# Sharing the long filter's taps among four engines, starting the state scan from direct loads, and centring layer norms by a matmul

### What does this kernel compute?

```python
x = x + delta_attention(layernorm(x))   # block 1
x = x + channel_mix(layernorm(x))       # block 2
x = x + mamba_and_fft(layernorm(x))     # block 3
x = x + experts(layernorm(x))           # block 4

# block 1: per head of 32 channels
q, k, v = silu(conv4(x @ Wq)), silu(conv4(x @ Wk)), silu(conv4(x @ Wv))
A   = tril(kb @ k.T, -1)                # in chunks of 32 tokens
inv = solve_triangular(eye + A, eye)
u, w = inv @ v, inv @ kb                # then a scan over the 16 chunks
local_short = causal_conv(v, 5 taps)
local_long  = causal_conv(v, 64 taps)
# gate: softmax over (short, long, delta, v) from their statistics, norm, @ Wo

# block 3: forward and backward branch, 256 channels, 16 states
delta = softplus(dt_proj(x_dbl[:64]) + b);  dA = exp(delta * A);  dBu = delta * B * x
h[t]  = dA[t] * h[t-1] + dBu[t];            y = sum_n h * C + D * x
# and: 2-D FFT of x, 5-tap conv over 512 channels, silu, inverse FFT, |.|, norm
```

### What does the change do?

1. **Layer norm.** TensorE multiplies by (identity minus 1/128), loaded from HBM, where it multiplied by 1/128; VectorE's subtraction of the mean falls away and ScalarE squares straight from PSUM. Five places use it.
2. **Taps.** Of the long filter's 64 taps, 44 stay on TensorE (11 groups, 4 of them at the end of the inputs stage, none between the levels), 4 go to VectorE in the inputs stage, and for 16 ScalarE multiplies and GpSimd adds. The v projection comes before q and k; the 16 shifted copies of v are issued ahead of the large loads, which move to a function of their own behind them. The constants' work is placed 44 to 62 nominal us later.
3. **Levels.** The identity is put into PSUM by a bf16 matmul and the level masks contain it, so VectorE has one operation a half instead of two; the copy of X goes to ScalarE, the mask of A to GpSimd.
4. **Projections of block 3.** The bf16 splits move from VectorE and GpSimd to TensorE and ScalarE, all eight shifted sums of the spectra go to GpSimd, and the order is by need; the first two convolution units (40 matmul instructions) leave this stage for the scan. The first four row loads read SBUF directly, with no store to HBM ahead of them.
5. **Scan.** Two tiles share one VectorE multiply (128x1024), eight pairs of row buffers instead of six, four h buffers; the plan of side work keeps a budget for each engine and places each piece after what it needs; the power sum goes from GpSimd to TensorE.

```diff
-    nc.tensor.matmul(m.ps[banks[0]][:, :], m.ones, x, start=True, stop=True).then_inc(S["ln_mean"], 1)
+    nc.tensor.matmul(m.ps[banks[0]][:, :], m.center, x, start=True, stop=True).then_inc(S["ln_centred"], 1)
...
-    nc.vector.tensor_tensor(m.s(scr[0]), x, m.ps[banks[0]][:, :], ALU.subtract).then_inc(S["ln_centred"], 1)
...
-    nc.vector.tensor_tensor(h, m.s(scr[0]), m.s(scr[2]), ALU.mult).then_inc(S["h_ready"], 1)
+    nc.vector.tensor_tensor(h, m.ps[banks[0]][:, :], m.s(scr[2]), ALU.mult).then_inc(S["h_ready"], 1)
...
-FIR_GROUPS = FIR_L // SHIFTS
-FIR_BETWEEN = {"gram": 5}
-GROUPS_BETWEEN = {"z": (0, 1, 2), "y": (0, 1, 2), "xr": 2, "axr": 2, "wu": 3, "kwu": 3}
+V_TAPS, G_TAPS = 4, 16
+FIR_GROUPS = (FIR_L - V_TAPS - G_TAPS) // SHIFTS
+PRODUCTS = 4
+TAPS_BETWEEN = {"gram": 4, "copied": (3, 3, 2), "xr": 2, "wu": 2}
+GROUPS_BETWEEN = {"inputs": 4, "z": (0, 0, 0), "y": (0, 0, 0), "xr": 1, "axr": 1, "wu": 2, "kwu": 3}
...
+        yield 24
+        long_taps(nc, pe, m, GROUPS_BETWEEN["inputs"], m.marks["taps_done"])
...
+        load_later(sp, m, d)
...
-                link(nc.vector.tensor_tensor(ch(m.s(WST)[:, gc]), ch(m.ps[Z_PS[g]][:, gc]), gmask(f"level{s}"), ALU.mult))
-                nc.vector.tensor_tensor(ch(m.s(ZST)[:, gc]), ch(m.s(WST)[:, gc]), gmask("ident_st"), ALU.add).then_inc(S["z_plus"], 1)
+                nc.vector.tensor_tensor(ch(m.s(ZST)[:, gc]), ch(m.ps[Z_PS[g]][:, gc]), gmask(f"level{s}"), ALU.mult).then_inc(S["z_plus"], 1)
...
-                if s < LEVELS[-1]:
-                    nc.vector.tensor_copy(m.s(XST)[:, gc], m.ps[Y_PS[g]][:, gc]).then_inc(S["x"], 1)
+                if i < len(LEVELS) - 1:
+                    v.wait_ge(S["x_copied"], 2 * i + g + 1)
...
+        def tap_products(k):                                  # ScalarE
+            for j in range(multiplied[0], multiplied[0] + k):
+                tap = FIR_L - V_TAPS - 1 - j
...
+                if j >= PRODUCTS:
+                    a.wait_ge(m.marks["tap_sums"], j - PRODUCTS + 1)
+                nc.scalar.activation(m.s(FIR_PRODUCT + j % PRODUCTS), tap_input(m, FIR_L, tap), ACT.Copy, scale=m.W("fir_l")[:, tap:tap + 1]).then_inc(m.marks["tap_products"], 1)
...
+        for j in range(G_TAPS):                               # GpSimd
+            g_.wait_ge(m.marks["tap_products"], j + 1)
...
+            nc.gpsimd.tensor_tensor(total, total, m.s(FIR_PRODUCT + j % PRODUCTS), ALU.add).then_inc(m.marks["tap_sums"], 1)
...
+    src = m.work[32 * b:32 * b + 32, at:at + 2, :].rearrange("p a n -> p (a n)") if q < 4 else m.rows[i, 32 * b:32 * b + 32, :]
...
-        for part, bank in zip(("odd", "even"), UNIT_PS):
-            ps = conv_products(m, 0, part)
...
-    EARLY = 2
-    order = [x for i in range(CONV + EARLY, CHAN) for x in cut(i, 5)]
+    order = [x for i in range(CONV, CHAN) for x in cut(i, 5)]
...
-    SPECTRAL_END = 52
+    SPECTRAL_END = 48
...
-            nc.vector.tensor_tensor(dbu_of(i), m.s(pair_of(i)[1]), m.ps[B_PS[i // GROUP % 2]][:, :], ALU.mult).then_inc(S["dbu"], 1)
+            nc.vector.tensor_tensor(both(*C_DBU[j % 2]), both(*slots), m.ps[B_PS[2 * j // GROUP % 2]][:, :].unsqueeze(1).to_broadcast([128, 2, L]), ALU.mult).then_inc(S["dbu"], 1)
```

More of the change, by code:

```diff
@@ L466, in raw_taps, with tap_input, long_taps @@
     return m.work[:, TAP_W, 0:4 * FIR_L].rearrange("p (q k) -> p q k", q=4)
+def tap_input(m, n, k):
+    vp = m.work[:, VS:VS + 2, :].rearrange("p a n -> p (a n)")
+    return vp[:, 64 - (n - 1) + k:64 - (n - 1) + k + L]
+def long_taps(nc, pe, m, k, done):
+    if k and not m.fir_groups:
+        pe.wait_ge(m.marks["tap_weights"], 4)
+        pe.wait_ge(m.loads["shifted"], 16 * 4 * SHIFTS)
+    for j in range(m.fir_groups, m.fir_groups + k):
+        back = SHIFTS * (FIR_L // SHIFTS - 1 - j)
+        for q in range(4):
+            last = nc.tensor.matmul(m.ps[FIR_PS][32 * q:32 * q + 32, :], stacked_taps(m)[:, q, j, :], shifted_values(m)[:, q, REACH - back:REACH - back + L],
+                                    start=(j == 0), stop=(j == FIR_GROUPS - 1))
+    m.fir_groups += k
+    if k and m.fir_groups == FIR_GROUPS:
+        last.then_inc(done, 1)
 def st_over_chunks(mask):
@@ L500, in tensor @@
         pe.wait_ge(S["h_ready"], 1)
-        for p in range(3):
-            pe.wait_ge(S["qkvw"], p + 1)
+        for i, p in enumerate((2, 0, 1)):
+            pe.wait_ge(S["qkvw"], i + 1)
             for j in range(4):
@@ L608, in l0_delta @@
     low, high = m.T("row_low")[:, 0:1], m.T("row_high")[:, 0:1]
-    FIR_PS = 6
-    tap_input = lambda n, k: vp[:, 64 - (n - 1) + k:64 - (n - 1) + k + L]
+    eye, eye_st = m.eye[:, 0:128], m.eye[:, 128:160].unsqueeze(1).to_broadcast([128, GRP, 32])
     def tensor(pe, S):
         yield 0
[L614 to L628, removed]
+        taps = lambda k: long_taps(nc, pe, m, k, m.marks["taps_done"])
         def by_head(out, slot, n, rhs):
@@ new lines, in dt, with parts @@
+                nc.tensor.matmul(m.ps[DT_PS[i]][:, :], m.W("dtproj")[:, 128 * i:128 * i + 128], m.s(C_T + 8 + e), start=True, stop=True).then_inc(S["dt"], 1)
+        def parts(e):
+            rows, bank = m.T("ident")[0:32, 0:32], m.ps[PART_PS[e]][0:32, :]
+            for j in range(1, 3):
+                pe.wait_ge(S["split"], 3 * e + j)
+                nc.tensor.matmul(bank, rows, m.s(C_T + 8 + e)[0:32, :], start=True, stop=False)
+                nc.tensor.matmul(bank, minus[0:32 * j, :], pc[0:32 * j, e, :], start=False, stop=True).then_inc(S["part"], 1)
@@ L1099, in scalar @@
+        spectrum(0)
+        x_dbl(0)
+        spectrum(1)
+        pe.wait_ge(S["xz_used"], 4)
+        dt(0)
+        parts(0)
+        spectrum(2)
+        x_dbl(1)
+        spectrum(3)
+        dt(1)
+        parts(1)
     def scalar(a, S):
@@ L1274, in l1_core @@
     closes = lambda x: x[2] == len(products(x[0]))
-    LEAVE, FINISH = 1, 3
-    def operands(unit, first, end):
-        kind = units[unit][0]
-        free = [("unit_out", unit - 1, unit - 2, LEAVE + 1)] if first == 0 else []
-        if kind == "chan":
-            return free + [("xc", end, 2 * end - 1, FINISH + 3)]
-        if kind == "time":
-            return free + [("unit_out", CHAN + end, CHAN + end - 1, LEAVE + 2)]
-        return free
-    cost = lambda x: (x[2] - x[1]) * width[units[x[0]][0]]
-    total, spent, ended, todo = sum(map(cost, order)), 0, {u_: -1 for u_ in range(EARLY)}, list(order)
-    SPECTRAL_END = 52
-    plan = []
-    for i in range(TILE_COUNT):
-        plan.append([])
-        share = total * min(1, (i + 1) / SPECTRAL_END)
-        while todo and spent + cost(todo[0]) / 2 <= share and all(ended.get(u_, i) + lag <= i for _, _, u_, lag in operands(*todo[0])):
-            x = todo.pop(0)
-            plan[-1].append(x)
-            spent += cost(x)
-            if closes(x):
-                ended[x[0]] = i
-    assert not todo, (todo, plan[-1])
-    LAST = TILE_COUNT + FINISH
-    ends = [[u_ for u_ in range(len(units)) if ended[u_] == i] for i in range(TILE_COUNT)] + [[] for _ in range(LAST)]
-    ends[0] = list(range(EARLY)) + ends[0]
-    squared = [ended[TIME + 4 * k + 3] + FINISH for k in range(2)]
-    POWER, MAG, STATS, RSTD, RATE, OUT, PROJ = (1, 2, 3, 4, 5, 6, 7)
-    step = lambda what, k: squared[k] + what
-    assert step(PROJ, 1) < TILE_COUNT, squared
+    cost = lambda x: (x[2] - x[1]) * width[units[x[0]][0]]
+    SPECTRAL_END = 48
     HALF_SUM = TILE_COUNT // 2 + 6
@@ L1312, in l1_core, with operands @@
     stat = lambda what, k: area[:, 8 * what + k:8 * what + k + 1]
-    evens = lambda i, kinds: [x for x in ends[i] if i >= 0 and units[x][0] in kinds and units[x][2] == "even"] if i >= 0 else []
+    c_copied = lambda i: i % GROUP == 2 and i // GROUP + 1 < GROUPS
+    def operands(unit, first, end):
+        kind = units[unit][0]
+        free = [("leave", unit - 2)] if first == 0 and unit >= 2 else []
+        return free + {"conv": [], "chan": [("xc", end - 1)], "time": [("leave", CHAN + end - 1)]}[kind]
@@ new lines, in plan @@
+    def plan():
+        p2 = range(4)
+        late = lambda kind, p: {"conv": CONV, "time": TIME}[kind] + 2 * p + 1
+        scalar = [[("leave", u_) for u_ in range(len(units))], [(w, p) for p in p2 for w in ("tanh", "gate")], [("square", p) for p in p2],
+                  [(w, k) for k in range(2) for w in ("log", "mag")], [("rstd", k) for k in range(2)], [("branch", k) for k in range(2)]]
+        pool = [[("join", p) for p in range(8)], [("xc", p) for p in p2], [("rates", k) for k in range(2)]]
+        vector, tensor = [[("stats", k) for k in range(2)]], [[("power", k) for k in range(2)], [("project", k) for k in range(2)]]
+        after = {("leave", u_): [("unit", u_)] for u_ in range(len(units))}
+        for p in p2:
+            after[("join", p)], after[("join", 4 + p)] = [("leave", late("conv", p))], [("leave", late("time", p))]
+            after[("tanh", p)], after[("gate", p)], after[("xc", p)] = [("join", p)], [("tanh", p)], [("gate", p)]
```

(89 more changed lines are left out.)

577 lines of the change are left out of this document (299 added, 278 removed).

### Where does the old version spend its time?

How to read it: one execution, slowest core, us unless ns; L and a number is a source line. 1 busy time by engine, 2 the same in 40 slices (tenths; PEclk the granted TensorE clock), 3 DMA queues, 4 the chain that set the end, 5 groups by cost and what they waited for, 6 DMA issues and landing times. The chain is left out here.

```text
span 489.2 us, 7413 instructions; the slowest of 8 cores (484.9 to 489.2 us)
## 1 busy us (share of the span) xinstructions
PE 363.0 (74%) x2916; PEld 200.0 (41%) x2916; DVE 288.0 (59%) x518; ACT 196.5 (40%) x342; POOL 122.2 (25%) x121
## 2 busy tenths in 40 slices
PE   3944479779675678938998897944555597899794
PEld 0423245522421236715646234620122355667562
DVE  2057431366831237986898898976723344875573
ACT  3041001233503344536546653556244364545341
POOL 0500000000000004436878875876500000000000
PEclk9997599959855779968888887876565578999898
DMA  8999200000000000096070250300000000000000
GB/s 210 345 324 302 62 4 5 4 2 3 0 0 0 0 1 0 28 257 146 1 172 1 54 119 0 87 1 1 0 0 0 1 1 1 0 1 0 1 12 11
DMA packets 6775, 26.38 MB, mean 54 GB/s; under 512 B 2122, under 2 KB 2378, under 8 KB 6228
## 3 DMA queue, kind: packets, MB, share of 16 engines
q1 hardware_dynamic: 6740, 25.90, 19.2%
HBM read 22.37 MB, written 2.36 MB: 51 GB/s over the span
## 5 line engine op out<-in xcount | busy, mean ns | idle before, releaser
L1559 POOL TENSOR_TENSOR work<-work 128x512 f32<-128x512 f32 x48 | 60.9, 1271 | 33.1 <-DVE work L1502 32.7
L1458 ACT ACTIVATE ps<-work,decay_rates 128x512 f32<-128x512 f32 x64 | 43.4, 685 | 35.7 <-DVE work L1502 17.1
L1372 PE MATMUL ps<-work 128*128 128x263 f32 (+1 forms) x184 | 54.1, 452 | 0.3 <-ACT work L1417 0.3
L1372 PEld LDWEIGHTS ps<-work 128*128 128x128 f32 x184 | 40.9, 226 | 17.3 <-issue 7.9
L1502 DVE TENSOR_TENSOR_SCAN work<-ps,work 128x512 f32<-128x512 f32 x32 | 38.9, 1216 | 11.5 <-issue 10.0
L634 PE MATMUL ps<-work 32*32 32x32 f32 (+1 forms) x1768 | 30.2, 221 | 19.3 <-issue 6.6
L1724 PE MATMUL ps<-work,weights 128*128 128x256 f32 x160 | 41.4, 404 | 2.5 <-DVE work L1766 2.1
L634 PEld LDWEIGHTS ps<-work 32*32 32x32 f32 x1768 | 25.9, 120 | 31.6 <-issue 18.3
L1724 PEld LDWEIGHTS ps<-work,weights 128*128 128x128 f32 x160 | 31.1, 201 | 11.0 <-issue 4.8
L1202 POOL MEMSET work<- 128x4 f32 x1 | 0.1, 103 | 127.9 <-DVEq L250 127.9
L1490 DVE TENSOR_TENSOR work<-work,ps 128x512 f32<-128x512 f32 x43 | 28.4, 661 | 3.1 <-issue 3.1
(11 more groups left out here) (342 smaller groups left out, 647.5 us busy)
## 6 DMA issues: line engine op xcount, KB each, us to landing
work<-scan_rows SPq DMA_DIRECT2D x64, 128.0 KB, 4.2
work<-in_fw_dram SPq DMA_DIRECT2D x1, 5120.0 KB, 27.0
weights<-in_w_dram SPq DMA_DIRECT2D x1, 3263.5 KB, 36.6
scan_rows<-work SPq DMA_DIRECT2D x4, 512.0 KB, 4.3
work<-work SPq DMA_DIRECT2D x16, 71.5 KB, 20.0
work<-in_time_dram SPq DMA_DIRECT2D x1, 1036.0 KB, 41.2
dft_chan_inv<-in_inv_dram SPq DMA_DIRECT2D x1, 1024.0 KB, 44.3
tables<-in_tab_dram SPq DMA_DIRECT2D x1, 781.0 KB, 10.2
```

Of the source, the lines that this page charges most:

```text
L1372: last = nc.tensor.matmul(bank(unit)[:, 0:width[units[unit][0]]], ps[j][0], ps[j][1], start=(j == 0), stop=(j == len(ps) - 1))
L1458: nc.scalar.activation(da_of(i)[:, :], m.s(pair_of(i)[0]), ACT.Exp, scale=m.a_rep[:, c:c + 1]).then_inc(S["da"], 1)
L1559: nc.gpsimd.tensor_tensor(hc(i), h_of(i), m.s(C_CREP + i // GROUP % 2), ALU.mult).then_inc(S["hc"], 1)
```

### What were the times without the change?

| | value |
|---|---|
| median of 3 runs | 490.64 us |
| profiled execution | 491.0 us, span of its slowest core 489.2 us |
| busy in the span: TensorE / VectorE / ScalarE / GpSimd | 74% / 59% / 40% / 25% |
| inputs and delta rule, to the first gate matmuls | about 0 to 105 us |
| block 3: projections, then scan | 176 to 215.6 us, then 215.6 to about 350 us |
| block 4 (second code block) | about 350 to 489 us |
| granted TensorE clock, mean over the slowest core | 0.80 of full speed |

### What was predicted before the run?

The prediction took the levels of the triangular inverse and block 3 as deciding. From 490.6 us it took 17 (delta rule), 3 (layer norms) and 10 (block 3) to reach 460.6, predicting 461 us, range 449 to 473.

### Did it help?

Change in run time: +1.4%.

The changed kernel took 496.05 us (median of 4 runs, 495.68 to 503.35) against 493.44 us for the kernel before beside it: a ratio of 1.0135, with a 95% interval of 1.0069 to 1.0202. The kernel is slower by about 1.3%, where 461 us had been forecast.

The account below looks back on a forecast made before the run.

Parts of the forecast that it names:

- The failed step: Levels of the triangular inverse: 4.5 us a level, about 15 us in all instead of 34.65, so 20 us less.
- The forecast for the delta rule: Delta rule: levels 20 us less, inputs stage about 3 us more, perhaps 2 us saved behind the levels; net 17 us less.
- Four groups in the inputs stage: End of the inputs stage: four filter groups wait for the shifted copies of v and give back about 3 us.
- Fewer groups behind the levels: Behind the levels: fewer filter groups save perhaps 2 us, which a late weight load may cost again.
- Layer norms: Five layer norms: each loses one VectorE pass of about 0.7 us; four lie on the path, 3 us less.
- Block 3: Projections and scan: 9.03 us of TensorE work moves into the scan, first-row waits go, about 6 us back late; net 10 less.
- The named danger, GpSimd's pace: Delta rule: 16 tap sums, 20 us, hold the copy of X; losing the 17 us, plus 12 in the scan, gives about 490.

### Why was the prediction wrong?

**The main cause: the levels of the triangular inverse go at the pace at which TensorE's instructions arrive from memory, and the change both bared that pace and slowed it.** The forecast missed by 35 us (461 against 496), and 20 to 22 of them lie in the delta rule, where the levels are. The levels hold 768 pairs of a 32x32 weight load and a matmul. The instructions come in packets of 16 KB, about 256 at a time, over the same DMA engines that carry the data. TensorE stands still after each 127 or 128 pairs, and goes on 1.3 to 1.5 us after the next packet has landed.

- *Slowed:* the change issues the large loads (10.4 MB, the first of 5,120 KB) from 30.5 us on, behind the shifted copies, so that they flow while the levels run. From 45 to 60 us the DMA engines were 0.96 busy and TensorE got 255 pairs, two packets in 15 us, with gaps of 4.4 to 5.7 us. The new order of loads put alone into the kernel before made that 1.8% slower (496.2 us, ratio 1.0179, interval 1.0098 to 1.0261). With the loads put back ahead of the copies, and the four filter groups moved from the inputs stage behind the levels, the changed kernel took 484.66 us instead of 496.05. Of these 11.4 us, 9.6 were won up to the first gate matmul; the rest, on balance, goes with the clock of the scan, of which more below. Cutting the late loads into small pieces changed little (494.31 us).
- *Bared:* also with quiet queues (share 0.07, in the kernel with the loads early) TensorE got its next 128 pairs or so only every 3.6 to 3.9 us. With the loads early the levels took 30.87 us; with half their small matmuls left out as well they took 19.97 us. That is 3.63 us for each 128 pairs, though TensorE needs about 2.2 us for them even at the slow clock (granted 0.50, 1.2 GHz). Two packets a level are over 7 us a level. The slow clock isn't what sets this pace: with long matmuls between the levels TensorE had a granted clock of 1.00 there, and still started anew every 3.6 us.

**The failed step: "no groups between the levels and one mask operation a half, I estimate 4.5 us a level".** The estimate took the filter groups and VectorE's rounds as what fills a level, and their removal as gain: three levels at about 15 us (three times 4.5 are 13.5) in place of 34.65. The levels went from 34.65 to 38.41 us instead. It left no room even for TensorE's own work: 256 pairs a level at 2.2 us for 128 are 4.3 us at the slow clock, and the clock was at 0.53 over these levels. In the kernel before, the groups of 8 large matmuls (about 1.9 us for 16 instructions) stood largely in time in which TensorE had no small ones to run; taking them out left the time as gaps. The clock differed too: before, with the groups between the levels, the granted clock was 0.94 from 60 to 75 us; after, with TensorE standing still again and again, it was 0.50 from 45 to 80 us. The trace of before could have told of the pace. From 34 to 80 us it has these waits (us in total, times, longest):

```profile
PEld ps L634 <- issue: 14.5, 8, 5.9
...
PE ps L634 <- issue: 4.8, 4, 2.0
```

The forecast for the delta rule, 17 us less, missed by 22: at the first gate the slowest core of the changed kernel was 5.3 us later (2.9 us on the average of all cores, a miss of 20). By stage the 5.3 us are 3.1 more ahead of the Gram products, 2.8 less from there to the levels, 3.8 more in the levels and 1.3 more behind them. Of the miss, 9.6 us came back with the loads early and the groups moved. Another 10.9 came with half the small matmuls left out, but 6.5 of these are what TensorE itself needs for them at the slow clock, so that 4.4 us more are shown to be waits for instructions.

**Four groups in the inputs stage, put at 3 us: right in size, in part by luck.** The first Gram product came 3.1 us later. The groups took 5.34 us after a 2.93 us wait for the copies, 8.3 us in all, but they filled a wait of 5.11 us that TensorE had there before and that the forecast did not count.

**Fewer groups behind the levels, put at 2 us less: it became 1.3 us more.** Seven groups stood there instead of ten. The forecast allowed that the gain might be lost.

**Layer norms, put at 3 us less: too high.** From the first gate to the projections of block 3 the kernel became 0.4 us shorter and behind the scan 0.9. The operation is gone, but at the norm ahead of block 3 the time from the first mean matmul to the projections was 6.0 us before and 6.15 after: its second matmul took 2.08 us at a granted clock of 0.50, where it had taken 1.13 us at 1.00.

**Block 3, put at 10 us less: it became 1.2 us more.** The projections lost 0.7 us. Their 40 matmul instructions left, and the waits for the first rows went, but the splits now lie in series on TensorE and ScalarE, ahead of what VectorE needs (a wait of 4.94 us on TensorE). In the scan TensorE's busy time rose from 112.6 to 124.0 us while VectorE's stayed (115.8 to 116.4), since 32 paired multiplies of 1,221 ns cost nearly what 64 single ones did (39.0 against 42.3 us). From 240 to 280 us and from 300 to 320 us TensorE was full. The scan took 143.0 us at a granted clock of 0.81, against 141.1 us before on a core at 0.81 too. On cores that granted 1.00 in the middle of the scan, the same scan took 137.5 to 137.8 us in the kernels with the loads early or cut small, against 139.0 to 139.4 us before. So the fuller scan wins about 1.6 us at the higher clock and loses about 2 at the lower one. This bears on the result: in the profiled executions two of the eight cores of the kernel before had the lower clock in the scan, and all eight of the changed kernel, whose scan took 3.4 us more on average. Next to the 2.9 us of the delta rule, that is the larger part of the 5.3 us by which the span of the average core grew; what lies between the two and behind them gave 1 us back. Which piece of the work in the scan makes it depend on the clock is open: leaving 16 of the moved products out was only seen at 1.00, where it gave nothing.

**The named danger, GpSimd's pace: wrong engine.** The forecast's way to a slower kernel was that 16 tap sums on GpSimd would hold the copy of X. In the tap sums GpSimd did wait, 19.9 us for ScalarE, which waited 23.8 us for TensorE; it was the last in the line, not the first. The time that this way was given, 490 us, lies near the 496 measured, but by another mechanism.

### What carries over to other kernels?

Where TensorE runs many small matmuls one after the other, count instructions as well as operations: here each 128 pairs of load and matmul took 3.6 us at best, whatever the engines could do. Idle time by "issue" at a regular count of instructions is the sign. Long matmuls put among such code are then nearly free (with 8 or 16 of them between the rounds the pitch was 3.6 us too), and taking them out gains little. Before large loads are moved to a later time, look at which dense code runs there, since its instructions come over the same DMA engines.

### What did the runs show of the hardware?

- Instructions of TensorE came in packets of 16 KB (7 packets, 0.11 MB). The pitch at which code went on was 3.6 to 3.9 us with quiet queues and 6.4 to 8.0 us under the large loads (the DMA engines at 0.96 from 45 to 60 us). A packet itself took no longer under the large loads: 0.92 to 0.97 us in the changed kernel, against 0.90 to 1.30 us with quiet queues. What grew was the time until it started: 5.1 and 5.7 us after TensorE had gone on at 46.81 and 54.25 us in the changed kernel, but 1.0 to 1.7 us after each new start with quiet queues. There the pitch is the sum of three steps: that start, the packet, and 1.3 to 1.6 us from its end until TensorE goes on. The Trainium skill ("Runtime: NRT & Kernel Launch", section "Instruction fetch mechanics") says that engines fetch code in 16 KiB blocks of 256 instructions over a DMA queue of their own; the trace agrees. It also says that the cost of a block's boundary is "mostly hidden"; here it was not, with gaps of 4.4 to 5.7 us under loads and 0.7 to 2.0 us without, and the measurement decides.
- The same scan had two lengths, 143.0 us where the granted clock was 0.81 of 2.4 GHz between 240 and 280 us, with TensorE full, and 137.7 us where it was 1.00. In one run of the kernel with the loads cut small, both stood side by side on cores of the chip, 0.81 on cores 6 and 7 alone, with like windows on VectorE; first core 6, then core 0:

```profile
240.00:260.00 20.00, 20.00 (x85) 12.97 (x84) 17.36 (x15) 9.87 (x18) 15.98 (x15) 0.81 0.44 106
...
240.00:260.00 20.00, 19.32 (x91) 12.36 (x90) 17.45 (x16) 10.33 (x20) 15.91 (x15) 1.00 0.44 106
```

  What decides between the two was not found. The kernel before had 0.81 on cores 4 and 5 alone, though cores 6 and 7 lie on the same die, and lost about 1.7 us by it in its scan. In the changed kernel all eight cores had 0.81 there (mean clock of the execution 0.772 to 0.779), so some 5 us of its scan against the kernel with the loads early belong to the clock and not to the delta rule.
